# Order of the first tiles, of the first expert's rows and of the reciprocal-rms stores in a graph and mixture-of-experts kernel

### Which function is being tuned?

```python
x = x + gnn(layernorm(x))        # adj @ (x @ weight) + bias
x = x + ffn(layernorm(x))
def ffn(z):
    for _ in range(2):
        xn = z * rsqrt(mean(z * z) + 1e-6) * norm_w
        # combine[t, e]: softmax over 4 groups, best 2; softmax over the 2 experts of each, best 1
        h = silu(xn @ w1[e].T)
        y = h @ w2[e].T
        z = z + sum_e combine[t, e] * y[t, e]
    return z
```

### What does the change do?

- SP's first loads: x tiles 0 to 5, adjacency tile 0, x tile 6, adjacency tile 1, and only then the wait for the constants and the small loads. The convolution's weights are issued from ScalarE's queue.
- ScalarE loads the Sqrt table ahead of the first variance; the root of tile 2 comes after the hi part of turned tile 0.
- VectorE normalises tiles 0 and 1 ahead of the weight remainders and makes the remainder of turned tile 0 right behind these.
- TensorE makes two unread products of full float32 ahead of the first turn and one ahead of the first support product, and 15 instead of 7 ahead of the first expert of loop 1.
- In both loops the gathered rows are scaled, turned and split ahead of `exponents` and `exps`; the second scaling comes ahead of the first remainder, the third behind it.
- In loop 2 the reciprocals of a group are made ahead of `route_a`, and one store per group writes them.

```diff
--- before.py
+++ after.py
@@ -344,17 +344,17 @@
 
             for i in range(XR):
                 load_x(i)
-                if i == 1:
-                    for k in range(KD):
-                        sp.dma_start(gw_raw[:, k * D:(k + 1) * D], gnn_w[k * P:(k + 1) * P, :]).then_inc(s_gw[k], 16)
+            for i in range(XR, XR + 2):
+                load_x(i)
+            load_adj(0)
+            load_x(XR + 2)
+            load_adj(1)
             sp.wait_ge(s_made, 1)
-            load_adj(0)
-            load_adj(1)
             sp.dma_start(bias[:], gnn_b.partition_broadcast(P)).then_inc(s_const, 16)
             sp.dma_start(w_norm[:], norm_w.partition_broadcast(P)).then_inc(s_const, 16)
             sp.dma_start(wr[:], w_route.rearrange("k p n -> p k n")).then_inc(s_const, 16)
             sp.dma_start(norm_col[:], norm_w.rearrange("(k p) -> p k", p=P)).then_inc(s_const, 16)
-            for i in range(XR, n_tiles):
+            for i in range(XR + 3, n_tiles):
                 load_x(i)
             for rows in zg:
                 for c in range(TOK, ROWS, P):
@@ -397,9 +397,9 @@
                                      ).then_inc(s_zin[i], 16)
                     for q, tiles in enumerate(groups):
                         sp.wait_ge(s_rr, q + 1)
-                        for i in tiles:
-                            n = n_tiles * L + i
-                            sp.dma_start(zg[L][i * P:(i + 1) * P, D:D + 1], rrms[:, n:n + 1]).then_inc(s_rst, 16)
+                        n = n_tiles * L + tiles[0]
+                        sp.dma_start(zg[L][tiles[0] * P:(tiles[-1] + 1) * P, D:D + 1].rearrange("(t p) o -> p (t o)", p=P),
+                                     rrms[:, n:n + len(tiles)]).then_inc(s_rst, 16)
                 sp.wait_ge(s_ct, NQ * (L + 1))
                 sp.dma_start(ct[L], CT[:]).then_inc(s_ctst, 16)
                 sp.wait_ge(s_ctst, 16 * (L + 1))
@@ -435,7 +435,7 @@
                 sp.wait_ge(s_sumst[b], 16 * ((n_tiles + 1 - b) // 2))
             sp.wait_ge(s_padz, 16 * (2 * PADS + 3))
             sp.wait_ge(s_wst, 16 * LOOPS)
-            sp.wait_ge(s_rst, 16 * n_tiles)
+            sp.wait_ge(s_rst, 16 * NQ)
             sp.wait_ge(s_add, 16 * M * E * LOOPS)
             sp.wait_ge(s_zout, 16 * n_tiles)
             sp.nop().then_inc(s_done, 1)
@@ -476,7 +476,7 @@
                     for i in range(n_tiles):
                         pool.wait_ge(s_zin[i], 16)
                         add(out, every[:, i:i + 1], z_in[:, i * D:(i + 1) * D], s_zout)
-                    pool.wait_ge(s_rst, 16 * n_tiles)
+                    pool.wait_ge(s_rst, 16 * NQ)
                 for t in range(M):
                     pool.wait_ge(s_idx0, M * L + t + 1)
                     gather(xin[:, t, :], zg[L], token(first, t), s_xin[t])
@@ -612,14 +612,17 @@
 
             act.nop().then_inc(s_osilu, HALVES)
             act.nop().then_inc(s_ohh, HALVES)
+            for k in range(KD):
+                act.dma_start(gw_raw[:, k * D:(k + 1) * D], gnn_w[k * P:(k + 1) * P, :]).then_inc(s_gw[k], 16)
             act.wait_ge(s_made, 1)
+            ready(ACT.Sqrt, 0)
             std_of(0)
             std_of(1)
             for k in range(KD):
                 act.wait_ge(s_gw[k], 16)
                 split_hi(gw[0][:, k * D:(k + 1) * D], gw_raw[:, k * D:(k + 1) * D], s_gwh)
             for i in range(n_tiles + 1):
-                if 1 <= i and i + 1 < n_tiles:
+                if 2 <= i and i + 1 < n_tiles:
                     std_of(i + 1)
                 if i >= 1:
                     j = i - 1
@@ -627,6 +630,8 @@
                     if j >= 2:
                         act.wait_ge(s_sup, j - 1)
                     split_hi(xnT[0][:, j % 2 * D:(j % 2 + 1) * D], xt_ps[:, j % 2, :], s_xnh)
+                    if j == 0:
+                        std_of(2)
                     if j >= 1:
                         act.wait_ge(s_sup, j)
                         split_hi(sup[0][:, (j - 1) * D:j * D], y_ps[:, (j - 1) % 2, :], s_suph)
@@ -666,12 +671,12 @@
                 if L == 0:
                     for c in range(CH - 1):
                         w2_hi(first, c)
+                for t in range(M):
+                    x_hi(first, t)
                 exps(L)
                 if L == 0:
                     w2_hi(first, CH - 1)
                 ready(ACT.Silu, 2)
-                for t in range(M):
-                    x_hi(first, t)
                 for e in range(E):
                     k = first + e
                     if e > 0:
@@ -774,6 +779,13 @@
             pe.nop().then_inc(s_oh, HALVES)
             pe.nop().then_inc(s_oht, HALVES)
             pe.wait_ge(s_made, 1)
+
+            def early(n):
+
+                for _ in range(n):
+                    pe.matmul(lg_ps[:], ident[:], xin[:, 0, 0:512], start=True, stop=True)
+
+            early(2)
             for i in range(n_tiles + 1):
                 if i < n_tiles:
                     pe.wait_ge(s_xn, i + 1)
@@ -783,6 +795,7 @@
                 if i >= 1:
                     j = i - 1
                     if j == 0:
+                        early(1)
                         pe.wait_ge(s_gwl, KD)
                     pe.wait_ge(s_xnl, j + 1)
                     if j >= 2:
@@ -821,7 +834,7 @@
             running(0, NQ - 1)
             idle(10)
             running_all(0, NQ - 1)
-            idle(7)
+            idle(15)
 
             def turn_x(k, t):
                 pe.wait_ge(s_sc, M * k + t + 1)
@@ -1109,17 +1122,19 @@
                 for j in range(i if i == 0 else i + 1, min(i + 2, n_tiles)):
                     dve.wait_ge(s_x[j % XR], 16 * (j // XR + 1))
                     moments(j, x_raw[j % XR])
-                if i < n_tiles:
-                    if i >= 2:
-                        dve.wait_ge(s_xnT, i - 1)
+                if i == 0:
+                    normalise(0, half[:, 0, :], x_raw[0], s_xn)
+                    normalise(1, half[:, 1, :], x_raw[1], s_xn)
+                elif 2 <= i < n_tiles:
+                    dve.wait_ge(s_xnT, i - 1)
                     normalise(i, half[:, i % 2, :], x_raw[i % XR], s_xn)
                 if i == 0:
                     for k in range(KD):
                         c = slice(k * D, (k + 1) * D)
                         dve.wait_ge(s_gwh, k + 1)
                         lo(gw[1][:, c], gw_raw[:, c], gw[0][:, c], s_gwl)
-                if i >= 1:
-                    j = i - 1
+                if i != 1:
+                    j = max(i - 1, 0)
                     c = slice(j % 2 * D, (j % 2 + 1) * D)
                     dve.wait_ge(s_xnh, j + 1)
                     lo(xnT[1][:, c], xt_ps[:, j % 2, :], xnT[0][:, c], s_xnl)
@@ -1230,23 +1245,25 @@
                             take_e0(L, q - 1)
                         if q >= 1 and q < NQ - 1:
                             take_counts(L, q - 1)
-                        route_a(L, q)
                         n = n_tiles * L + tiles[0]
                         dve.wait_ge(s_rms, n + len(tiles))
                         dve.reciprocal(rrms[:, n:n + len(tiles)], rms[:, n:n + len(tiles)]).then_inc(s_rr, 1)
+                        route_a(L, q)
                 else:
                     route_a(L, NQ - 1)
                 take_e0(L, NQ - 1)
                 if L > 0:
                     take_counts(L, NQ - 2)
                 take_counts(L, NQ - 1)
-                exponents(L)
                 if L == 0:
                     w2_lo(first, 0)
-                for t in range(M):
-                    scale(first, t)
-                for t in range(M):
-                    x_lo(first, t)
+                scale(first, 0)
+                scale(first, 1)
+                x_lo(first, 0)
+                scale(first, 2)
+                x_lo(first, 1)
+                x_lo(first, 2)
+                exponents(L)
                 for e in range(E):
                     k = first + e
                     if e > 0:
```

### What does the profiler show before the change?

How to read it: one execution, slowest core, us unless ns; L and a number is a source line. 1 busy time by engine, 2 the same in 40 slices (tenths; PEclk the granted TensorE clock), 3 DMA queues, 4 the chain that set the end, 5 groups by cost and what they waited for, 6 DMA issues and landing times.

```text
span 798.6 us, 11069 instructions
## 1 busy us (share of the span) xinstructions
PE 763.5 (96%) x3941; PEld 672.1 (84%) x3941; DVE 540.8 (68%) x1032; ACT 340.3 (43%) x590; POOL 255.6 (32%) x196
## 2 busy tenths in 40 slices
PE   5999999989999999999999998999999999999994
PEld 3678788769989899998989786998989888989893
DVE  6836766569687786867775347868677458677730
ACT  3424443344445464453646172544435334535430
POOL 0000000015552624426260271454362235262501
PEclk9999999999999999999999999999999999999997
DMA  6674554845766668676575694677666267765313
GB/s 245 140 237 153 205 178 156 305 147 171 194 210 164 186 181 193 224 182 176 140 184 167 155 215 112 181 179 230 175 174 163 76 165 233 176 184 137 76 15 39
DMA packets 56583, 136.28 MB, mean 171 GB/s; under 512 B 14448, under 2 KB 14448, under 8 KB 56512
## 3 DMA queue, kind: packets, MB, share of 16 engines
q1 hardware_dynamic: 40592, 102.27, 38.2%
q0 software_dynamic: 15920, 33.09, 22.8%
HBM read 108.40 MB, written 26.94 MB: 169 GB/s over the span
## 4 chain that ended last, share of the span: by engine, by line
PE 87%; DVE 6%; DMA 3%; issue 1%; ACT 1%; POOLq 0%; POOL 0%; DVEq 0%; SPq 0%; ACTq 0%
PE h_ps L877 11%; PE h_ps L879 11%; PE h_ps L878 11%; PE y_ps L918 10%; PE y_ps L917 10%; PE y_ps L916 10%; PE y_ps L715 4%; PE y_ps L717 4%; PE y_ps L716 4%; PE xt_ps L710 4%; PE y_ps L728 3%; PE h_ps L747 2%; DMA out<-y_ov,idx_out_ov 1%; DVE W L938 1%; DVE stats L941 1%
## 5 line engine op out<-in xcount | busy, mean ns | idle before, releaser
L877 PE MATMUL h_ps<-area,W 128*128 128x384 f32 x512 | 171.5, 335 | 1.9 <-DVE area L938 1.4
L446 POOL DMA_INDIRECT xin<-z_rows,idx x48 | 60.6, 1262 | 349.6 <-DVE idx L1000 170.8
L879 PE MATMUL h_ps<-area,W 128*128 128x384 f32 x512 | 171.2, 334 | 0.0
L878 PE MATMUL h_ps<-area,W 128*128 128x384 f32 x512 | 171.1, 334 | 0.0
L938 DVE TENSOR_TENSOR W<-raw,W 128x1024 fp32r<-128x1024 f32 (+1 forms) x132 | 156.9, 1203 | 13.3 <-ACT W L546 13.3
L546 ACT CAST W<-raw 128x1024 fp32r<-128x1024 f32 (+1 forms) x132 | 130.1, 1035 | 79.5 <-PE y_ps L918 78.8
L916 PE MATMUL y_ps<-W,hT 128*128 128x512 f32 x384 | 151.9, 395 | 0.0
L918 PE MATMUL y_ps<-W,hT 128*128 128x512 f32 x384 | 150.2, 391 | 0.0
L917 PE MATMUL y_ps<-W,hT 128*128 128x512 f32 x384 | 150.0, 391 | 0.0
L610 ACT ACTIVATE tmp<-h_ps 128x384 f32<-128x384 f32 x128 | 63.0, 492 | 117.6 <-PE h_ps L879 117.0
L938 DVE TENSOR_TENSOR hT<-tmp,hT 128x384 fp32r<-128x384 f32 x128 | 71.7, 560 | 56.8 <-ACT hT L611 56.2
(11 more groups left out here) (173 smaller groups left out, 1029.8 us busy)
## 6 DMA issues: line engine op xcount, KB each, us to landing
raw<-w SPq DMA_DIRECT2D x128, 512.0 KB, 5.0
raw<-adj_t SPq DMA_DIRECT2D x11, 704.0 KB, 4.3
z_rows<-zbuf SPq DMA_DIRECT2D x22, 256.5 KB, 3.5
cb<-counts SPq DMA_DIRECT2D x16, 352.0 KB, 5.2
raw<-x SPq DMA_DIRECT2D x11, 256.0 KB, 3.2
half<-x SPq DMA_DIRECT2D x11, 256.0 KB, 2.6
out<-half SPq DMA_DIRECT2D x11, 256.0 KB, 3.8
hT<-z_rows SPq DMA_DIRECT2D x11, 256.0 KB, 4.7
```

The lines of the kernel that those rows point to most:

```text
L446: pool.indirect_dma_start(dst, None, rows, bass.IndirectOffsetOnAxis(ap=index, axis=0)).then_inc(ready, 16)
L877: pe.matmul(dst, w1_part(0, kd, fb), xT[0][:, kd, :], start=(kd == 0), stop=False)
L878: pe.matmul(dst, w1_part(0, kd, fb), xT[1][:, kd, :], start=False, stop=False)
L879: mm = pe.matmul(dst, w1_part(1, kd, fb), xT[0][:, kd, :], start=False, stop=(kd == KD - 1))
```

### How long did it take before?

| | |
|---|---|
| Median of 3 runs | 800.14 us (798.75 to 802.21) |
| The profiled execution | 800.44 us, its span in the profile 798.6 us |
| TensorE busy | 763.5 us (96%) |
| VectorE busy | 540.8 us (68%) |
| ScalarE busy | 340.3 us (43%) |
| GpSimd busy | 255.6 us (32%) |
| Moved by DMA | 136.28 MB, 171 GB/s on average |

### Did it help?

New time over old: 0.9968, so close to no change.

| | before | after |
|---|---|---|
| Median of 20 runs | 800.16 us | 797.37 us |
| Ratio | | 0.9968, 95% interval 0.9959 to 0.9978 |
| The profiled execution | 800.44 us, span 798.6 | 797.23 us, span 795.4 |

The account below looks back on a forecast made before the run. TensorE work was taken as 87% of the chain, with waits at three places. 3.2 - 0.1 + 0.9 = 4.0 us off 800.44 gave 796.4 profiled, 796.1 in the median; range 794.6 to 798.9.

Parts of the forecast that it names:

- parts 1 and 2: First tiles, 3.2 us gained; first rows of loop 1, -0.1 us.
- part 3: Router stage of loop 2: earlier gather and moved exponents bring the first expert forward, 0.9 us (bounds 0.2 to 1.6).
- Part 1, the start of product 0: First tiles: first support product starts at 10.3 instead of 11.92, between 9.85 and 10.95; gain 1.6 us.
- Part 1, the clock: First tiles: unread float32 products raise the clock, so product 0 takes 3.0 instead of 4.55; 1.6 us.
- Part 2: First rows of loop 1: first expert 1.2 earlier, given back at the second expert's first turn; -0.1 us.
- Part 3, "the gather starts 0.7 earlier and is now bound by the index": Loop 2's first gather: stores held it; earlier reciprocal and one store free it, start 484.65 instead of 485.33.
- Part 3, the exponents: Loop 2: first scaling no longer waits behind the exponents (0.91), starting at 489.05 instead of 489.94.
- the late store: Rival, loop 2: grouped store lands at 491.8, first gather 6.6 later, 803.6 us; chance 3%.
- The clock in loop 2: Rival, router stage of loop 2: the clock does not fall, sum 4.7, 795.4 us; chance 12%.
- The late tiles: Rival: x tiles 0 and 1 later than allowed, first tiles gain only 1.6 us; 22% together with cold start.

Follow-up runs that it names:

- SP alone: Changed kernel with the convolution's weights issued from SP between x tiles 1 and 2, as before: 795.77 us, ratio 0.9949; two further kernels also load them so.
- The two edits alone: Kernel before with only loop 2's reciprocal ahead of the ranking and one store per group: 799.97 us, ratio 1.0003.

### Why was the prediction right or wrong?

The time lies in the range and the direction is right, 1.2 us short of the forecast. By the profiled execution, 3.2 - 0.1 + 0.9 became 2.8 - 0.4 + 0.8. The steps of parts 1 and 2 held, with one term mis-sized; the first step of part 3 was wrong, and that its sum still came out is luck.

- **Part 1, the start of product 0** (forecast 10.3): mis-sized. It was 10.60, up to 11.4 in other runs, and 10.9 in the mean of eight. I put it in the middle between no contention (9.85) and full contention (10.95). By the profiles with SP alone the second queue costs 0.6 in the mean, and 0.9 by the first of them. The forecast that tile 1 is kept back was right, by 0.6. The table load was over at 4.03, earlier than I had it, which gained nothing: the root of tile 0 then waited 0.47 for its variance. The Trainium skill's sentence on transfers of several issuers (DMA: Bandwidth & Descriptors, Issuing engines are not separate DMA queues) was the better guide here: the transfers of several issuers run on the same 16 engines, and only issue time is saved. The trace agrees: the first product started at 10.60 with two queues and at 9.72 with one.
- **Part 1, the clock**: the step held. Twelve products at full level, read 3.04 behind the start (3.0 forecast), four instructions of 3.78 in all (3.5). Without the early products it is lost. The gain was 1.5 from start to read against the kernel before (4.55 became 3.04), where I had 1.6; within the new order the products are worth 2.0 (4.99 became 3.04).
- **Part 2**: the step held in mechanism and size. First expert 1.3 earlier relative to the gather (1.2 forecast), then given back: the wait of 1.0 (1.3 forecast), the turn 0.2 earlier relative to the gather (0.1 later forecast). In the changed kernel run again it was 0.2 later, so the turn's shift is within the scatter. Moving the exponents back takes the wait away. That Silu's table costs 1.28 and no more holds again: the load at 172.17 is followed by the activation at 173.47. By the drain that the Trainium skill adds (ScalarE: Activation LUTs, What ACT_TABLE_LOAD costs) the activation would have come about 1.4 later; the trace does not agree with it, as 0.02 lies between the two.
- **Part 2, not foreseen**: the gather of loop 1 waited 0.6 more for its store. It differs as much between profiles of the same first tiles. It is a part of the difference between my 4.0 and the profile's 3.2, and not of the kernel.
- **Part 3, "the gather starts 0.7 earlier and is now bound by the index"**: this step failed. The gather was bound by the index before the change as well: 485.33 - 484.36 = 0.97, against 0.97 to 0.98 in all kernels after but one (1.08), while the row named the store as releaser. The two edits alone measured 1.0003. I let the gather start as soon as the index's instruction ends, without a row that shows such a start; 0.8 lies between the two in every one.
- **Part 3, the exponents**: held. The first scaling moved by 1.2 more than the index (0.9 forecast) and the part is worth 0.8. The right sum came partly from a wrong step: 0.7 of the 0.9 was to be carried by the gather, which gained nothing. That 0.8 stands beside 0.9 is luck.
- **The rivals**: the late store (803.6) is out. The clock in loop 2 is not a yes or no: it fell in the changed kernel too (0.53 to 0.62 from 478 to 482), but earlier, and was back at 1.00 for the counts. In the changed kernel run again it did not fall at all, and from the turn of the second expert to the first expert of loop 2 it took 298.5 instead of 298.8 (299.6 in the kernel before): 0.3 of the 0.7 that I had for this case. The late tiles took a part of the forecast without being the case of their own that I described.

What stays open: what the 0.98 between index and gather consists of; why the clock fell with fifteen products in one profile; whether the second queue and the moved exponents cost time in the median, where the intervals overlap; and why their two gains were not seen to add.

### What carries over to other kernels?

Before moving small work "out of the way" of a critical hand-over, ask whether the engine that takes it has a full list on the far side; hidden under a transfer it was free, and behind the hand-over it cost what it saved. The one reordering tried inside the full list did not help, as the wait only changed its place. And before an edit is aimed at the releaser that a profile names, subtract the other conditions of the same wait: a fixed distance to one of them in several kernels says more than the name.

### What was not expected of the hardware?

- From the start of the index's instruction to the start of the gather that uses it, 0.97 to 0.98 us passed in loop 2 in 13 of 14 profiles (1.08 in the other), with the reciprocals that are stored made anything from 1.5 to 3.1 us ahead of the index.
- The granted clock in the hand-over to loop 1 fell in all four profiles with seven unread products. With fifteen it fell in one of ten (0.65 and 0.50 from 166 to 170), whose lists in this stage are those of another kernel where it stayed at 1.00.
- From the issue of the last 256 KB store to the gather that waits for it, 4.8 to 6.1 us passed in loop 1, with the DMA engines full at the issue (a share of 1.15 from 155 to 157 us in the kernel after).
